# Moving per-row products from VectorE to ScalarE in two stages of a graph network kernel

### What does this kernel compute?

```python
def _L1_gnn_ref(x, edge_index, edge_weight, W, b):        # convolution
    norm = dis[src_f] * ew_f * dis[dst_f]
    h = x @ W
    msgs = norm[:, None] * h[src_f]
    out = jax.ops.segment_sum(msgs, dst_f, num_segments=n)
    conv = out + b
    out = (1.0 - ALPHA1) * conv + ALPHA1 * x
    return jax.nn.elu(out)

def _L2_gnn_ref(...):                                      # attention
    h1, h2, h3, h4 = [_node_proj(x, W, b, node_type) ...]  # weights chosen by node type
    w5e = jnp.einsum('mf,mfh->mh', edge_feat, W5[edge_type]) + b5[edge_type]
    num = jnp.sum(h3[edge_dst] * (h4[edge_src] + w5e), axis=-1)
    score = jax.nn.softmax((num / jnp.sqrt(HEAD_DIM))[:, None], axis=-1)[:, 0]
    msg = score[:, None] * (h2[edge_src] + w5e)
    return h1 + jax.ops.segment_sum(msg, edge_dst, num_segments=n)

x = _layernorm(x + _L1_gnn_ref(...), axis=-1)
x = _layernorm(x + _L2_gnn_ref(...), axis=-1)
```

### Which lines change?

Four products of a row with one number per row leave VectorE, three of them whole and one its lower half (`x_typed[:, :, 0:D]`). Each was one VectorE instruction over all tiles; on ScalarE it becomes one activation (Copy with a scale column) for each tile of 64 columns: 9 for `weighed` and for `msg`, 8 for the lower half of `x_typed` and for `x3`. In convolution the 9 stand behind the exponential of the group before, the 8 at the end of the step. In attention the 8 and the 9 follow the exponential of the scores, ahead of two PSUM copies. VectorE's order in attention becomes: sum of squares, own_split, weights, compare_across, then a wait for `msg`, remainder and third, bands. The rest is semaphores and their waits.

```diff
--- before.py
+++ after.py
@@ -2926,7 +2926,7 @@
         def convolution():
             with ExitStack() as c:
                 s = c.enter_context(phase_semaphores(nc, "f1_", SUM_NAMES + (
-                    "weighed", "o", "neg", "exp", "centred", "square", "sum_sq", "log", "rstd", "typed", "typed_psum", "typed_T", "proj", "h",
+                    "weighed", "o", "neg", "exp", "centred", "square", "sum_sq", "log", "rstd", "rstds", "typed", "typed_low", "typed_psum", "typed_T", "proj", "h",
                     "own_loaded0", "own_loaded1", "types_loaded0", "types_loaded1", "onehot", "h_stored0", "h_stored1")))
                 rows_loaded, own_loaded, types_loaded, h_stored = [[s[f"{n}{h}"] for h in range(2)] for n in (
                     "rows_loaded", "own_loaded", "types_loaded", "h_stored")]
@@ -3027,6 +3027,7 @@
 
                             pe.wait_ge(s["typed_T"], b.g)
                         pe.wait_ge(s["typed"], b.g + 1)
+                        pe.wait_ge(s["typed_low"], b.g + 1)
                         pe.sem_inc(pe_passed, 1)
                         for t in range(WIDE):
                             ins = nc.tensor.transpose(typed_psum[:, t * P:(t + 1) * P], x_typed[:, t, :], ident[:])
@@ -3052,6 +3053,22 @@
                         act.wait_ge(s["neg"], b.g + 1)
                         nc.scalar.activation(exped[:], neg[:], ACT.Exp, scale=-1.0).then_inc(s["exp"], 1)
 
+                    def weigh(b):
+                        if b.at(-2).exists:
+
+                            act.wait_ge(s["agg"], b.g - 1)
+                        act.wait_ge(s["numbers"], b.g + 1)
+                        act.wait_ge(rows_loaded[b.h], (b.round + 1) * 16 * K)
+                        for k in range(K):
+                            ins = nc.scalar.activation(weighed[b.h][:, k, :], in_rows[b.h][:, k, :], ACT.Copy, scale=sums.numbers[b.h][:, 1, k:k + 1])
+                        ins.then_inc(s["weighed"], 1)
+
+                    def scaled_low(b):
+                        act.wait_ge(s["rstds"], b.g + 1)
+                        for t in range(WIDE):
+                            ins = nc.scalar.activation(x_typed[:, t, 0:D], centred[:, t, :], ACT.Copy, scale=rstd_0[:, t:t + 1])
+                        ins.then_inc(s["typed_low"], 1)
+
                     def pair_copied(b, pair):
                         if pair % 2 == 0 and b.at(-1).exists:
 
@@ -3084,6 +3101,8 @@
                             typed_copied(ll)
                         if l.exists:
                             exponential(l)
+                        if b.exists:
+                            weigh(b)
                         if ll.exists:
                             pair_copied(ll, 0)
                             pair_copied(ll, 1)
@@ -3095,21 +3114,15 @@
                             root(l)
                         if ll.exists:
                             pair_copied(ll, 3)
+                        if l.exists:
+                            scaled_low(l)
 
                     turns(act, step)
 
                 @block.vector
                 def _(dve):
-                    links = Links(dve, s["link"], 2 * 6)
+                    links = Links(dve, s["link"], 2 * 5)
                     link = links.link
-
-                    def weigh(b):
-                        if b.at(-2).exists:
-
-                            dve.wait_ge(s["agg"], b.g - 1)
-                        dve.wait_ge(rows_loaded[b.h], (b.round + 1) * 16 * K)
-                        weights = numbers_all[:, bass.ds(b.g, 1), 1, :].rearrange("p g k -> p (g k)")
-                        nc.vector.tensor_tensor(weighed[b.h][:], in_rows[b.h][:], weights.unsqueeze(2).to_broadcast([P, K, D]), ALU.mult).then_inc(s["weighed"], 1)
 
                     def convolved(b):
 
@@ -3124,6 +3137,9 @@
                         link(nc.vector.scalar_tensor_tensor(v[:], o[:], 0.0, exped[:], ALU.max, ALU.add))
                         link(nc.vector.scalar_tensor_tensor(v[:], v[:], -1.0, x_all[:, b.tiles, :], ALU.add, ALU.add))
                         link(nc.vector.tensor_reduce(total[:], v[:], AX.X, ALU.add))
+                        if b.at(-1).exists:
+
+                            dve.wait_ge(s["typed_low"], b.g)
                         nc.vector.scalar_tensor_tensor(centred[:], per_group(total[:]), -1.0 / D, v[:], ALU.mult, ALU.add).then_inc(s["centred"], 1)
 
                     def compare_types(b):
@@ -3136,12 +3152,11 @@
                     def scale(b):
                         dve.wait_ge(s["rstd"], b.g + 1)
                         link(nc.vector.tensor_tensor(rstd_1[:], rstd[:], ntype_all_f[:, b.tiles], ALU.mult))
-                        link(nc.vector.tensor_tensor(rstd_0[:], rstd[:], rstd_1[:], ALU.subtract))
+                        nc.vector.tensor_tensor(rstd_0[:], rstd[:], rstd_1[:], ALU.subtract).then_inc(s["rstds"], 1)
                         if b.at(-1).exists:
 
                             dve.wait_ge(s["typed_psum"], b.g)
-                        nc.vector.tensor_tensor(x_typed[:, :, D:2 * D], centred[:], per_group(rstd_1[:]), ALU.mult)
-                        nc.vector.tensor_tensor(x_typed[:, :, 0:D], centred[:], per_group(rstd_0[:]), ALU.mult).then_inc(s["typed"], 1)
+                        nc.vector.tensor_tensor(x_typed[:, :, D:2 * D], centred[:], per_group(rstd_1[:]), ALU.mult).then_inc(s["typed"], 1)
 
                     def step(b):
                         l = b.at(-1)
@@ -3152,10 +3167,9 @@
                         if l.exists:
                             convolved(l)
                         if b.exists:
-                            weigh(b)
+                            dve.wait_ge(s["weighed"], b.g + 1)
                             if b.at(2).exists:
                                 sums.take_index(b.at(2), 0)
-                            dve.wait_ge(s["weighed"], b.g + 1)
                             sums.dve_remainder(dve, b, weighed[b.h])
                         if l.exists:
                             centre(l)
@@ -3175,7 +3189,7 @@
         def attention():
             with ExitStack() as c:
                 s = c.enter_context(phase_semaphores(nc, "f2_", SUM_NAMES + (
-                    "w_loaded0", "w_loaded1", "hw", "product", "score", "exp", "msg", "centred", "square", "sum_sq", "log", "rstd", "x3", "kept",
+                    "w_loaded0", "w_loaded1", "hw", "product", "score", "exp", "weight", "msg", "centred", "square", "sum_sq", "log", "rstd", "x3", "kept",
                     "x3_psum", "x3_T", "z", "z_out", "z_stored0", "z_stored1",
                     "nodes_loaded0", "nodes_loaded1", "across", "h3_remainder", "h3_split", "h3_rows")))
                 rows_loaded, w_loaded, z_stored, nodes_loaded = [[s[f"{n}{h}"] for h in range(2)] for n in ("rows_loaded", "w_loaded", "z_stored", "nodes_loaded")]
@@ -3350,6 +3364,22 @@
                         act.wait_ge(s["log"], b.g + 1)
                         nc.scalar.activation(rstd[:], log[:], ACT.Exp, scale=-0.5).then_inc(s["rstd"], 1)
 
+                    def scaled(b):
+                        act.wait_ge(s["rstd"], b.g + 1)
+                        if b.at(-1).exists:
+
+                            act.wait_ge(s["kept"], b.g)
+                            act.wait_ge(s["x3_psum"], b.g)
+                        for t in range(WIDE):
+                            ins = nc.scalar.activation(x3[:, t, :], centred[:, t, :], ACT.Copy, scale=rstd[:, t:t + 1])
+                        ins.then_inc(s["x3"], 1)
+
+                    def messages(b):
+                        act.wait_ge(s["weight"], b.g + 1)
+                        for k in range(K):
+                            ins = nc.scalar.activation(msg[b.h][:, k, :], h24_rows[b.h][:, k, 0:D], ACT.Copy, scale=weight[:, k:k + 1])
+                        ins.then_inc(s["msg"], 1)
+
                     def step(b):
                         l, ll = b.at(-1), b.at(-2)
                         if ll.exists:
@@ -3362,11 +3392,13 @@
                         if b.exists:
                             act.wait_ge(s["score"], b.g + 1)
                             nc.scalar.activation(exped[:], below[:], ACT.Exp, scale=HEAD_DIM ** -0.5).then_inc(s["exp"], 1)
+                        if l.exists:
+                            root(l)
+                            scaled(l)
+                        if b.exists:
+                            messages(b)
                         if ll.exists:
                             pair_copied(ll, 2)
-                        if l.exists:
-                            root(l)
-                        if ll.exists:
                             pair_copied(ll, 3)
                         if l.exists:
                             act.wait_ge(s["x3"], l.g + 1)
@@ -3376,7 +3408,7 @@
 
                 @block.vector
                 def _(dve):
-                    links = Links(dve, s["link"], 2 * 5)
+                    links = Links(dve, s["link"], 2 * 4)
                     link = links.link
 
```

(27 more changed lines are left out.)

### Where does the old version spend its time?

One profiled execution on the slowest core, in us unless ns is written; L12 is line 12 of the kernel. 1 busy time (PEld: TensorE's weight loads), 2 busy tenths in 40 slices (PEclk: granted clock), 3 DMA queues, 4 the chain that ended last, 5 costly groups with the idle time before them and its releaser, 6 DMA issues. The chain is left out here.

```text
span 4058.5 us, 87182 instructions
## 1 busy us (share of the span) xinstructions
PE 2616.5 (64%) x27690; PEld 2068.2 (51%) x27690; DVE 2774.1 (68%) x6543; ACT 1309.7 (32%) x2946; POOL 2813.3 (69%) x2423
## 2 busy tenths in 40 slices
PE   0677676777777775888856777775767777233332
PEld 0455555555555554666645555554555555233332
DVE  2455555455555555556648888886999998688887
ACT  0233333332333332454434444442333333111111
POOL 0577777777777774776767777664777775777775
PEclk9777777777777776999987888777888899555555
DMA  6566666666666665677743444444777775233222
GB/s 274 137 135 130 132 134 136 132 133 130 138 126 134 136 132 95 145 161 162 158 106 99 111 106 110 102 102 126 191 193 190 190 194 164 64 72 72 67 71 58
DMA packets 1022870, 532.46 MB, mean 131 GB/s; under 512 B 720786, under 2 KB 947549, under 8 KB 1021174
## 3 DMA queue, kind: packets, MB, share of 16 engines
q1 hardware_dynamic: 909622, 422.02, 40.8%
q0 software_dynamic: 111456, 83.89, 14.2%
q10 hardware_dynamic: 1728, 25.76, 1.5%
HBM read 318.17 MB, written 213.26 MB: 131 GB/s over the span
## 5 line engine op out<-in xcount | busy, mean ns | idle before, releaser
L2481 POOL DMA_INDIRECT sent_sum<-x_all,m_scat_idx x392 | 644.1, 1643 | 271.2 <-DMA sent_sum<-x_all,m_scat_idx 143.6
L3257 POOL DMA_INDIRECT f_h_rows<-h_t,f_index x441 | 497.8, 1129 | 187.9 <-issue 123.6
L2996 POOL DMA_INDIRECT f_rows<-y_t,f_index x441 | 451.5, 1024 | 179.6 <-issue 122.5
L3516 POOL DMA_INDIRECT f_rows<-z_t,f_index x441 | 440.4, 999 | 167.1 <-issue 132.0
L2469 POOL DMA_INDIRECT x_all<-in_x,m_idx x392 | 425.4, 1085 | 138.3 <-issue 118.8
L552 PE MATMUL bank<-f_rows,f_S 128*128 128x64 bf16 x1127 | 179.7, 238 | 405.1 <-DVE f_third L2245 384.6
L552 PE MATMUL bank<-f_third,f_S 128*128 128x64 bf16 x3381 | 437.6, 217 | 0.0
L552 PE MATMUL bank<-f_rest,f_S 128*128 128x64 bf16 x3381 | 437.3, 218 | 0.0
L2792 DVE TENSOR_TENSOR x_all<-bank,m_r_parts 128x512 f32<-128x512 f32 x147 | 82.0, 558 | 476.0 <-ACT m_r_parts L2639 476.0
L552 PEld LDWEIGHTS bank<-f_third,f_S 128*128 128x128 bf16 x3381 | 374.6, 114 | 0.0
L552 PEld LDWEIGHTS bank<-f_rest,f_S 128*128 128x128 bf16 x3381 | 373.3, 114 | 0.5
(11 more groups left out here) (293 smaller groups left out, 7808.4 us busy)
## 6 DMA issues: line engine op xcount, KB each, us to landing
f_w_rows<-w_t SPq DMA_DIRECT2D x49, 576.0 KB
sent_sum<-x_all ACTq DMA_DIRECT2D x12, 2096.0 KB, 29.8
m_src_row<-in_src_lin SPq DMA_DIRECT2D x49, 512.0 KB
w_t<-x_all SPq DMA_DIRECT2D x49, 512.0 KB
f_own<-own_t SPq DMA_DIRECT2D x98, 256.0 KB, 2.7
h_t<-f_h_out SPq DMA_DIRECT2D x98, 256.0 KB
z_t<-f_z_out SPq DMA_DIRECT2D x98, 256.0 KB
m_in_parts<-parts_t SPq DMA_DIRECT2D x49, 432.0 KB, 4.3
```

What stands on the lines that cost most here:

```text
L2481: pool.indirect_dma_start(sent_sum[k], bass.IndirectOffsetOnAxis(ap=scat_idx[e.h][:, t:t + 1], axis=0), rows_b[e.h][:, t, :], None, comput ...
L2996: pool.indirect_dma_start(in_rows[b.h][:, k, :], None, y1_t, bass.IndirectOffsetOnAxis(ap=sums.index[b.h][:, k:k + 1], axis=0)).then_inc(r ...
L3257: pool.indirect_dma_start(h24_rows[b.h][:, k, :], None, h24_t, bass.IndirectOffsetOnAxis(ap=sums.index[b.h][:, k:k + 1], axis=0)).then_inc ...
L3516: pool.indirect_dma_start(in_rows[b.h][:, k, :], None, z3_halves, bass.IndirectOffsetOnAxis(ap=sums.index[b.h][:, k:k + 1], axis=0)).then_ ...
```

### What were the times without the change?

| | |
|---|---|
| time, median of 3 runs | 4056.0 us (4048.13 to 4064.06) |
| the profiled execution | 4062.11 us, span 4058.5 us |
| busy over the span | DVE 2774.1 us (68%), ACT 1309.7 us (32%), PE 2616.5 us (64%), POOL 2813.3 us (69%) |
| convolution, 2200 to 2400 us | DVE busy 169.86, ACT 89.46, PE 150.25, POOL 150.82 of 200 us, PE clock 0.84 |
| attention, 3000 to 3200 us | DVE busy 193.75, ACT 67.44, PE 141.57, POOL 158.54 of 200 us, PE clock 0.89 |

### What was predicted before the run?

VectorE was taken to pace attention and, about 85% busy, to wait for ScalarE's exponential in convolution. Attention's 1.7 and convolution's 1.8 us more made 3.5 us in 49 steps, 170 us slower, 4225; forecast 4215 us, range 4110 to 4310.

### What happened to the run time?

New time over old: 1.084, so slower.

The kernel after takes 4400.16 us (4389.31 to 4406.56) against 4060.03 us, ratio 1.084 (95% interval 1.081 to 1.0869). The profiled execution has a span of 4399.9 us against 4058.5.

What follows compares the result with a forecast made beforehand.

Steps and rivals of the forecast that it cites:

- That VectorE sets the pace in attention, and yet the change is slower: Attention: VectorE busy 193.75 of 200 us, yet the step goes from 13.2 to 14.9 us; slower overall had chance 0.85.
- The chain in convolution: Convolution: nine activations (1.4) and remainder (0.7) before centring, eight (1.4) replacing 1.3 us of VectorE; 1.8 us more a step.
- The price of one activation: ScalarE, both stages: one 64-column activation taken at 0.15 us, between 0.11 and 0.20.
- the dearest: ScalarE, both stages: upper price of 0.20 us an activation, giving 4308 us for the kernel.
- the likeliest case: ScalarE, both stages: price of 0.15 us for one 64-column activation.
- That the stretch over TensorE stays at 9.8 us: Attention, end of third to end of next score exponential: runs over TensorE and PSUM copies, so stays 9.8 us.
- root, handoffs and latency in attention: Attention, behind the score exponential: root 0.6 us and about 0.3 us of latency, added to the 17 activations' 2.6.

### Why was the prediction right in direction and too small?

**The main cause.** The two stages are closed chains through TensorE, ScalarE and VectorE, and the change put 17 ScalarE activations of 64 columns into each step of them in place of two VectorE instructions of 0.7 us. Nine of them take 2.24 us and eight 2.02. With each group of 8 or 9 activations made one activation over all tiles (without the product, everything else the same) the kernel took 4035.25 us instead of 4400.16; with only the scale column left out of them 4183.09 us. So the length of ScalarE's work in the chain is the cause of the whole loss: about 217 us hang on the scale column and about 148 us on the number of instructions. The 1.4 us a step taken off VectorE in each stage brought nothing that can be seen: its waits grew instead, from 55.8 us for the exponential of convolution to 307.3 us for `weighed`, and from 1.7 us to 127.5 us ahead of the remainder of `msg`.

**That VectorE sets the pace in attention, and yet the change is slower: right.** VectorE was 97% busy there, but the chain was nearly as long as the step: from the end of `third` (the last of VectorE's three parts, for which TensorE's sums wait) to the end of the score exponential 9.8 us passed, from there to the next `third` 3.4 us, and only 0.4 us of this was slack. Two limits were close to tied. With the products left on VectorE and only its order changed (`compare_across` put between the message product and its remainder, the sum of squares earlier, the root ahead of two PSUM copies on ScalarE) the kernel took 4099.7 us, 1.0102 times as long (1.0058 to 1.0147): VectorE's busy time was the same, 12.7 us a step, the exponential to `third` took 4.3 us instead of 3.4, and the step 13.90 us instead of 13.16.

**The chain in convolution: right in its order, too short in its length.** The prediction had the nine activations and the remainder between exponential and centring, and eight more ahead of the transposes, 1.8 us a step in all. The trace shows centring 3.05 us behind the exponential where it was 0.10, the step is 3.25 us longer, and the stage went from 673.8 to 824.4 us. The wait of 1.7 us for the exponential that it started from is that of one step; over the stage it was 55.8 us, 1.1 us a step.

**The price of one activation: the first step that failed.** The prediction took 0.15 us, with 0.20 as the dearest, and the measured spacing is 0.239 us. It had taken the 0.07 us after which a read of 16 columns from PSUM was followed, and 0.83 ns for each further column, to get 0.11 us for 64 columns. For copies from SBUF to SBUF the kernel with the scale column left out shows 0.147. To that the column adds 0.092 us, the difference that the logarithm with a column (0.30 us) and the exponential without one (0.21) had shown before the change; it belonged in the likeliest case, and not only in the dearest. 17 x 0.09 us x 49 steps are 75 us in each stage, 150 us of the miss. The Trainium skill, "ScalarE: Activation LUTs", section "What ACT_TABLE_LOAD costs", puts an activation with immediate scale and bias at 186 ns plus 0.833 ns a column, a pointer operand at about 93 ns more, and the overlap with the next at about 93 ns. For 64 columns that makes an estimate of 239 and 332 ns alone and 0.146 and 0.239 us in a row. The traces agree: 239 and 333 ns, 0.147 and 0.239 us.

**That the stretch over TensorE stays at 9.8 us: wrong, the second step that failed.** It took 10.9 us. The busy time of its 142 matmuls rose from 6.2 to 7.3 us, which is the whole difference, and TensorE's granted clock over them fell from 0.74 to 0.60: before, the first 1.5 us of the sums ran at 1.00, and after, all of the sums at 0.50 (1.2 GHz). By the medians over all steps the stretch went from 9.7 to 10.8 us; 1.1 us in 49 steps is 54 us more. In the three other kernels with shorter attention steps (13.3 to 14.3 us) its median was 9.7 us. This also accounts for most of the difference between the 217 us that the scale column was worth and the 34 x 0.092 us x 49 = 153 us of its own price.

**The sum.** The prediction added up to 4225 us and forecast 4215; measured were 4400.16. Expected above before were 165 us (4225 against 4060). To these come 150 for the activations and 54 for the stretch, less about 20 since root, handoffs and latency in attention were put 0.4 us a step too high: 349 us, measured 340.

**What stays open.** Why TensorE's clock is low from the first sum on in steps of 17 us. TensorE stood idle for 5.4 us ahead of them, against 2.6 in the kernel before. But with 96 unused matmuls in that gap (2.5 us of idle left) the clock in the sums was 0.50 in the steps of 17 us, and the kernel took 4402.0 us. In six early steps of that kernel the same stretch ran at 0.73 to 1.00 with as much idle time, and these steps took 14.4 to 15.9 us. What separates the two patterns was not tested. It was not tested either whether convolution's chain lengthened by its clock too; two profiles of its unchanged code differ by 0.5 us a step.

### What carries over to other kernels?

Before work is taken off a busy engine, follow the closed chain of the pipelined loop, from an instruction to itself one step later, through all engines, and look for waits inside it. Where there is next to none, the busy engine has no gain to give, and what is put into the chain elsewhere beyond its slack is paid: of 1.4 us of `compare_across` 0.7 us came through, and the 17 activations of attention lie in the chain with all their 4.2 us. One VectorE instruction over 8 or 9 tiles with a broadcast operand (0.68 to 0.76 us) becomes 2.0 to 2.2 us as one ScalarE activation for each tile of 64 columns. Of the 0.239 us for each, 0.092 are the scale column and, by the runs, about 0.09 the instruction itself: without the column nine took 1.41 us and one over all nine tiles 0.67, which is 0.74 us for eight more. Independent work of the busy engine (here `compare_across`) belongs behind the last link of the chain, where it fills a wait, not in front of it.

### What was not expected of the hardware?

The granted clock of one and the same stretch of matmuls differs between the kernels: 6.2 us of busy time at 0.74 in a step of 13.2 us, 7.3 us at 0.60 in a step of 17.0 us. In a step of the kernel before the clock fell after the sums had begun, and in one of the kernel after it was at 0.50 from the first sum on, behind 5.4 us in which TensorE had been idle (first two rows before, last two after):

```profile
3003.50:3005.00 1.50, 1.33 (x46) 1.36 (x47) 1.50 (x5) 0.81 (x4) 0.99 (x2) 1.00 0.21 44
3005.00:3006.50 1.50, 1.50 (x35) 1.50 (x32) 1.47 (x5) 0.40 (x2) 1.22 (x1) 0.51 0.35 97
3318.60:3321.00 2.40, 2.20 (x42) 2.23 (x43) 2.37 (x11) 0.00 (x0) 1.79 (x3) 0.50 0.69 200
3321.00:3323.00 2.00, 2.00 (x42) 2.00 (x40) 0.21 (x2) 0.00 (x0) 1.39 (x3) 0.50 0.73 175
```

Filler matmuls, which ran at 1.00 and ended 2.5 us before the stretch, did not raise it in the steps of 17 us:

```profile
3319.80:3322.60 2.80, 2.72 (x52) 2.75 (x53) 2.24 (x10) 0.00 (x0) 2.13 (x3) 0.50 0.67 186
3322.60:3325.50 2.90, 2.90 (x59) 2.90 (x57) 1.53 (x2) 0.00 (x0) 2.05 (x3) 0.50 0.83 230
3325.50:3327.40 1.90, 1.89 (x40) 1.57 (x37) 1.04 (x3) 0.00 (x0) 1.60 (x2) 0.90 0.24 65
3314.30:3317.40 3.10, 3.04 (x98) 2.90 (x96) 1.30 (x4) 3.10 (x15) 0.00 (x0) 1.00 0.49 148
```

The first three rows are the stretch, in order of time, and the last is the filler, in the same view (clock in the third column from the right). Neither the idle time ahead of the stretch nor the filler alone tells which clock it gets: in an earlier step of the same kernel, with the same idle time, all 142 matmuls ran at 1.00 (4.86 us).
